# Moving the masked decay factors of a Mamba-2 layer from GpSimd to VectorE, as 16-bit pairs

### Which function is being tuned?

```python
zxbcdt = u @ W_in.T                      # z 1024, x 1024, B 128, C 128, dt 16
xBC = silu(causal_conv4(xBC) + conv_b)
dt = softplus(dt + dt_bias);  A = -exp(A_log)
dA_cs = cumsum(dt * A)                   # inside a chunk
diff = dA_cs[..., :, None, :] - dA_cs[..., None, :, :]
L = exp(where(mask, diff, -inf))
M = (C @ B^T)[..., None] * L * dt
y_diag = einsum('bcijh,bcjhp->bcihp', M, x)
states = einsum('bcsh,bcsn,bcshp->bchpn', decay_last * dt, B, x)
y = y_diag + (C . previous state) * exp(dA_cs) + Dp * x
y = rmsnorm(y * silu(z)) * norm_w
x1 = layernorm(u + y @ W_out.T)
hidden = silu(x1 @ Wq_up) * (x1 @ Wq_gate)     # ternary weights
out = layernorm(x1 + hidden @ Wq_down)
```

### What was edited?

`mask` is taken out of GpSimd's program and put into VectorE's, at the same places of PLAN. `a16` holds every factor twice, side by side, and the product reads the triangle and the factors as pairs, so that the innermost dimension of every operand is two adjacent 16-bit elements; before, the factor's innermost dimension had stride 0. Waits and signals keep their values. The number of instructions and of elements stays as it was.

```diff
-        a16 = sb("a16", [P, 2, NC * H], F16)
+        a16 = sb("a16", [P, 2, NC * H, 2], F16)
...
-                then(v.tensor_copy(a16[:, 0, :], low))
-                v.tensor_tensor(a16[:, 1, :], low, a16[:, 0, :], ALU.subtract).then_inc(sem["a16_done"], 1)
+                twice = low.unsqueeze(2).broadcast_to([P, NC * H, 2])
+                then(v.tensor_copy(a16[:, 0, :, :], twice))
+                v.tensor_tensor(a16[:, 1, :, :], twice, a16[:, 0, :, :], ALU.subtract).then_inc(sem["a16_done"], 1)
...
+            def mask(t, c, grp):                      # in vector_program
+                k = NC * t + c
+                if c == 0:
+                    ve.wait_ge(sem["tr_full"], (XT + 1) * (t + 1))
+                    ve.wait_ge(sem["silu"], CT * (t + 1))
+                ve.wait_ge(sem["a16_done"], t + 1)
+                ve.wait_ge(sem["dk_full"], 4 * (k - 1) + 2 * grp + 2)
+                for part in range(2):
+                    av = a16[:, part, c * H + grp * HG:c * H + (grp + 1) * HG, :]
+                    i = v.tensor_tensor(am[:, 2 * grp + part, :].rearrange("p (h i r) -> p h i r", h=HG, r=2),
+                                        av.unsqueeze(2).broadcast_to([P, HG, P // 2, 2]),
+                                        tri_le16[:, :].rearrange("p (i r) -> p i r", r=2).unsqueeze(1)
+                                        .broadcast_to([P, HG, P // 2, 2]), ALU.mult)
+                    if part:
+                        i.then_inc(sem["am_done"], 1)
...
-            def mask(t, c, grp):                      # in pool_program
-                k = NC * t + c
-                if c == 0:
-                    po.wait_ge(sem["tr_full"], (XT + 1) * (t + 1))
-                    po.wait_ge(sem["silu"], CT * (t + 1))
-                po.wait_ge(sem["a16_done"], t + 1)
-                po.wait_ge(sem["dk_full"], 4 * (k - 1) + 2 * grp + 2)
-                for part in range(2):
-                    av = a16[:, part, c * H + grp * HG:c * H + (grp + 1) * HG]
-                    i = g.tensor_tensor(am[:, 2 * grp + part, :].rearrange("p (h i) -> p h i", h=HG),
-                                        av.unsqueeze(2).broadcast_to([P, HG, P]),
-                                        tri_le16[:, :].unsqueeze(1).broadcast_to([P, HG, P]), ALU.mult)
-                    if part:
-                        i.then_inc(sem["am_done"], 1)
```

More of the change, by code:

```diff
@@ L976, in vector_program @@
             does = dict(setup=setup, inw=inw, outw=outw, ffw=ffw, ffw_end=ffw_end, u_scale=u_scale, u_split=u_split,
-                        scale_z=scale_z, mix=mix, cb=cb_, gate=gate, xdt=xdt_, decay=decay, y_state=y_state,
+                        scale_z=scale_z, mix=mix, cb=cb_, gate=gate, mask=mask, xdt=xdt_, decay=decay, y_state=y_state,
                         new_state=new_state, y_chunk=y_chunk, turn_y=turn_y, project=project_out, turn_x1=turn_x1,
@@ L1291, in ffn_last @@
                 row_scale(t, c, "out_mv", "out_nm")
-            does = dict(setup=setup, mix=mix, mask=mask, xs=xs_,
+            does = dict(setup=setup, mix=mix, xs=xs_,
                         new_state=new_state, skip=skip, rms=rms, project=project_out, ffn_last=ffn_last)
```

### What does the profiler show before the change?

The page is one execution under the profiler, slowest core; times in us unless marked ns, Lnnn a source line. Parts: engine busy times, 40 slices in busy tenths (PEclk is TensorE's granted clock), DMA queues, the critical chain, the costliest instruction groups (busy, mean ns, idle before and its releaser), DMA issues.

```text
span 1830.5 us, 22283 instructions
## 1 busy us (share of the span) xinstructions
PE 1656.4 (90%) x8300; PEld 857.0 (47%) x8300; DVE 1274.6 (70%) x2049; ACT 700.8 (38%) x1119; POOL 645.5 (35%) x571
## 2 busy tenths in 40 slices
PE   4468879999999989999899989999899998999798
PEld 2234434555444544454445544445444544445443
DVE  6787796766757677577767677676775777667544
ACT  5734443334433344323533344333443235333322
POOL 2255500465024720266104640247202660056400
PEclk9678889999999999999999999999999999999999
DMA  5144420001000010001000010000100000000000
GB/s 197 71 148 160 151 81 1 1 26 39 7 1 12 18 41 1 1 18 42 11 1 2 28 35 7 1 16 16 39 1 1 18 24 7 0 1 24 12 1 23
DMA packets 26827, 58.66 MB, mean 32 GB/s; under 512 B 5728, under 2 KB 6240, under 8 KB 24672
## 3 DMA queue, kind: packets, MB, share of 16 engines
q1 hardware_dynamic: 26720, 57.24, 9.1%
HBM read 48.85 MB, written 8.39 MB: 31 GB/s over the span
## 4 chain that ended last, share of the span: by engine, by line
PE 45%; DVE 27%; issue 8%; ACT 8%; POOL 6%; DMA 0%; DVEq 0%; POOLq 0%; ACTq 0%
PE psF L593 20%; PE psM L440 8%; PE psF L602 8%; DVE work L867 4%; DVE work L812 3%; POOL S L1259 3%; PE psF L574 2%; DVE work L858 2%; DVE work L892 2%; ACT work L1130 2%; DVE S L885 1%; PE psF L526 1%; DVE st L912 1%; DVE work L897 1%; PE psM L574 1%
## 5 line engine op out<-in xcount | busy, mean ns | idle before, releaser
L1235 POOL TENSOR_TENSOR work<-a,tri_le 128x1024 f16<-128x1024 f16 x128 | 257.6, 2036 | 532.1 <-PE psM L489 532.1
L593 PE MATMUL psF<-x1T,Wup 128*128 128x512 f16 x1024 | 243.7, 381 | 13.8 <-DVE work L941 12.4
L593 PE MATMUL psF<-x1T,Wgate 128*128 128x512 f16 x1024 | 241.9, 379 | 0.0
L440 PE MATMUL psM<-uTs,Win 128*128 128x512 f16 x960 | 225.4, 389 | 9.0 <-DVE Win L696 3.8
L602 PE MATMUL psF<-Wdown,hid 128*128 128x512 fp8e4 x1024 | 229.1, 379 | 0.4 <-DVE hid L951 0.4
L440 PE MATMUL psM<-Win,uTs 128*128 128x512 f16 (+1 forms) x1152 | 204.2, 327 | 3.5 <-DVE work L892 3.5
L951 DVE TENSOR_TENSOR hid<-work,hid 128x512 f16<-128x512 f32 x128 | 110.7, 865 | 136.6 <-ACT hid L1163 136.6
L812 DVE SCALAR_TENSOR_TENSOR work<-work,cw 128x512 f32<-128x512 f32 x240 | 179.8, 749 | 5.7
L1172 ACT ACTIVATE work<-psF,wsc 128x512 f32<-128x512 f32 x128 | 87.3, 687 | 215.1 <-PE psF L593 205.2
L593 PEld LDWEIGHTS psF<-x1T,Wup 128*128 128x128 fp8e4 x1024 | 99.9, 98 | 129.7 <-DVE work L941 15.9
L593 PEld LDWEIGHTS psF<-x1T,Wgate 128*128 128x128 fp8e4 x1024 | 100.2, 98 | 121.2 <-issue 0.5
(11 more groups left out here) (168 smaller groups left out, 2429.9 us busy)
## 6 DMA issues: line engine op xcount, KB each, us to landing
uTf<-in_uT SPq DMA_DIRECT2D x8, 1024.0 KB, 5.6
hid<-in_W_upT SPq DMA_DIRECT2D x8, 1024.0 KB, 4.8
res<-in_u SPq DMA_DIRECT2D x32, 256.0 KB, 2.7
hid<-in_W_gateT SPq DMA_DIRECT2D x8, 1024.0 KB, 4.8
hid<-in_W_downT SPq DMA_DIRECT2D x8, 1024.0 KB, 5.4
out_y<-x SPq DMA_DIRECT2D x32, 256.0 KB, 2.0
hid<-in_W_inT SPq DMA_DIRECT2D x4, 512.0 KB, 8.1
work<-in_W_inT SPq DMA_DIRECT2D x1, 2048.0 KB, 12.7
```

Source lines behind the costliest of these rows:

```text
L440: i = mm(bank, w if channels_out else x, x if channels_out else w, start=(kd == 0 and wi == ui), stop=(kd == KD - 1 and wi == 1))
L593: ins = mm(bank[:, :], Wm[:, kd, e * P:(e + 1) * P], x1T[:, i, kd, :], start=(kd == 0 and i == 0), stop=(kd == KD - 1 and i == 1))
L1235: i = g.tensor_tensor(am[:, 2 * grp + part, :].rearrange("p (h i) -> p h i", h=HG), av.unsqueeze(2).broadcast_to([P, HG, P]), tri_le16[:, ...
```

### What were the times without the change?

| what | us |
|---|---|
| time, median of 3 | 1833.47 (1831.70 to 1836.36) |
| the profiled execution: its time | 1831.78 |
| the profiled execution: its span | 1830.5 |
| PE busy | 1656.4 (90%) |
| DVE busy | 1274.6 (70%) |
| ACT busy | 700.8 (38%) |
| POOL busy | 645.5 (35%) |
| mean granted TensorE clock | 0.962 of full speed |

### What did the forecast say?

The prediction took TensorE to bound most of the kernel (1656.4 of 1830.5 us busy). A net 1.3 us in 16 of 24 chunks, 21 us, less some 8 taken back, gave +13 us: 1846 us, range 1830 to 1868.

### Faster or slower?

Change in run time: +2.1%.

The kernel takes 1872.03 us (median, 1870.53 to 1873.65) against 1833.38 us for the kernel before in the same runs: 1.0211 times as long, 95% interval 1.0196 to 1.0226, so 38.7 us slower. The profiled execution has a span of 1871.7 us, at a mean granted TensorE clock of 0.953.

What follows compares the result with a forecast made beforehand.

Steps and rivals of the forecast that it cites:

- What is removed: 128 GpSimd mask instructions, 257.6 us, go away; nothing in the chain waits for them directly.
- The rate: 128 VectorE masks with paired 16-bit operands take 0.65 us each instead of 1.21, about 83 us in all.
- The group behind the first gate product: Two of a chunk's four masks stand behind the gate product, where VectorE idles, and cost nothing.
- The group ahead of y_chunk: Two masks before what TensorE awaits at y's transposition add 1.3 us, perhaps 0.6 more queuing behind GpSimd's skip.
- The relief: On VectorE, the gate products lose their GpSimd neighbour and give back some 0.6 us a chunk.
- The exposure: Net 1.3 us counts in 16 of 24 chunks, 21 us; later idle time takes back some 8.
- The rival, pairs without effect: If pairs bring no faster rate, masks cost 155 us on VectorE, time about 1868 us; no separate chance given.

### Why the prediction had the sign but not the size

The forecast was 1846 us, 13 us slower, with an upper end of 1868 us; measured were 1872.03 us, 38.7 us slower. **The main cause: the masks were put on VectorE at two places that are links of the chain from one chunk's state to the next, VectorE to GpSimd to ScalarE and back. Moved for three of each tile's four chunks, with the same instructions on the same engine, to where VectorE idles for ScalarE, they left a kernel of 1823.71 us, 48.3 us less than 1872.03.**

**What is removed: 257.6 us on GpSimd, on no chain.** Right as far as looked: through the fourth tile's three chunk boundaries the chain of waits of the kernel before has no mask in it. GpSimd's busy time fell by 260 us, and the time rose.

**The rate: 0.65 us a mask with pairs, 83 us in all.** The rate was right, the sum too low. The median was 684 ns, and 1218 ns with the factor's innermost dimension at stride 0, so the pairs do bring nearly twice the rate. The sum was 106.4 us and not 83, as some masks took longer, up to 2389 ns; with both groups moved away from GpSimd's skip it was 89.8 us. The Trainium skill, "Vector Engine (DVE) Microarchitecture Reference", section "Performance modes — why throughput varies by op and dtype", says that a two-source 16-bit op runs at the doubled rate where a row is read again and again, and at the single rate where one element is; by that rule the kernel's pairs should be fast and the unpaired form slow, and the 684 and 1218 ns agree.

**The group behind the first gate product (VectorE's product that makes the first half of the gate z) costs nothing, as VectorE idles there.** This step failed. The idle time of 3.7 us is ahead of the gate product, where VectorE waits for ScalarE's tanh. Behind it stands the residual of the FFN of the tile before. Its statistics feed a norm on GpSimd and ScalarE, and ScalarE takes the tanh for the second gate product only after that norm. So 1.2 us on VectorE go through three engines into the second gate product, xdt, the decay products, x1 and the next state. With this group alone on VectorE the kernel took 1862.92 us, 29.3 us more than before, or 1.22 us for each of the 24 chunk boundaries if all of it is spread over them (a boundary is the time from one chunk's decay of the state to the next in the same tile). The first boundary of each of the six middle tiles grew by that 1.2 us; the group takes 1.28 us. With the first group already out of the way, moving this one too brought less, 16.4 us (1840.08 to 1823.71), for two reasons that the trace shows: beside all four masks GpSimd's part in the norm of y took 0.87 us instead of 0.55, and in the fourth tile's boundary from chunk 1 to 2 TensorE, at a mean granted clock of 0.88, was the longer way (28.44 us and 28.46). The forecast looked at whether VectorE was idle near the place, and not at who waits for the instructions behind it.

**The group ahead of y_chunk (the sum of y's parts and its product with the gate): 1.3 us, and 0.6 us of waiting for GpSimd's skip.** Right in size: it took 2.01 and 2.29 us in the two boundaries looked at, against 1.28 us where it stood free. The Trainium skill, "SBUF — State Buffer", section "Who interferes with whom", says that a VectorE instruction with two SBUF inputs contends with a GpSimd instruction that reads SBUF; that agrees with the 0.7 to 1.0 us.

**The relief: the products of y with its gate, without a GpSimd neighbour, give back 0.6 us a chunk.** Right: their mean went from 69.4/64 = 1.08 us to 48.3/64 = 0.75 us, two a chunk, 0.66 us. With both groups out of the way the kernel ended 10.5 us below before, this relief included.

**The exposure: a net 1.3 us in 16 of 24 boundaries, and later idle time takes back 8 us, so 13 us.** This failed too. With the group ahead of y_chunk alone on VectorE the kernel took 1862.63 us, 29.1 us more than before, spread over all 24 boundaries 1.21 us each. TensorE's waits were taken as the measure of what lies on the path, and TensorE, busy 90% of the time, as the bound. In phase 2 there are two ways from one chunk to the next, a serial chain of small steps on VectorE, ScalarE and GpSimd, and TensorE's own work, and the longer one counts. In the kernel after it was the chain: in the fourth tile's first boundary no piece of the chain of waits is TensorE's. When each of the 128 masks was made 0.53 us longer, the first two boundaries of a middle tile grew by 2.1 us, four masks' worth, and the kernel took 1940.64 us in a single execution against 1872.03, 68.6 us more for 67.8 us more of VectorE's time.

Something was taken back all the same, against the kernel before. Its boundary from chunk 1 to 2 was held by TensorE: 26.8 us at a mean granted clock of 0.94, 28.3 to 28.5 us at 0.88. After the change it took 28.5 to 28.6 us in every middle tile, at a full clock. So three of the six tiles lost 1.8 us there and three lost 0.15 to 0.25, and the first tile came out only 1.6 us behind.

**Not foreseen: the clock.** In a tile's first chunk TensorE's wait grew from 1.41 to 2.86 us, and the 12 gate matmuls behind it ran partly at a granted clock of 0.50, the lower of its levels (1.2 GHz), 4.39 us instead of 2.75. With ten more matmuls in that wait they took 2.75 us, and the kernel 1873.23 us, no less than 1872.03. The lower clock then came in the next boundary, at a mean of 0.88, and in the fourth tile that took 28.62 us instead of 28.60. TensorE wasn't the link that the chain waited for in either.

**The rival, pairs without effect: 1868 us.** Too low by 73 us for what it describes: the masks then took 1218 ns and the kernel 1940.64 us. It is the same two errors, a free second group and exposure taken as partial.

What stays open: alone on VectorE, the group ahead of y_chunk cost 29.1 us and the one behind the gate 29.3 us, together 38.7. The overlap of 20 us lies in each tile's first and third boundary and in the first phases. With the first group alone, x1 waits 0.85 us for TensorE's projection in one boundary; the rest wasn't accounted for.

### What carries over to other kernels?

Before work is moved to another engine, follow what stands behind its new place in that engine's order, through every engine that waits for it, until it comes round to the next iteration; an engine at 71% busy can still be the one whose every microsecond counts. The hole to look for is one with the wait ahead of it: what is put in front of an instruction that already waits for another engine is free up to that wait, and what is put right behind it is not. The waits of the busiest engine don't measure what a delay costs, as they may only shift. Where a stretch has two ways of nearly the same length, as here the chain and TensorE's own work, a delay on the one shows only by what it stands above the other, and two delays taken one by one needn't add up.

### What did the hardware show that wasn't expected?

- A drop of the granted clock can cost 1.7 us in one kernel and nothing in the next. In the kernel before, the boundary from chunk 1 to 2 took 26.8 us at a mean granted clock of 0.94 and 28.3 to 28.5 at 0.88; with both groups moved it took 25.4 to 25.5 at full clock, 26.8 at 0.94 and 28.5 at 0.88. With the masks in the chain it took 28.6 us at 1.00, and in the fourth tile 28.6 at 0.88 when matmuls had been added ahead.
- Matmuls in a wait of TensorE moved the fall of its clock and didn't remove it: the 12 matmuls behind the wait went from 4.26 to 4.44 us back to 2.75, the lower clock came in the next boundary, and the mean of the run stayed at 0.953.
- Only the innermost two elements have to lie side by side for the doubled rate: a factor repeated over 64 pairs at stride 0, and a triangle repeated over 8 heads at stride 0, still ran at 684 ns for 1024 elements.
